# The order of the last steps of a sparse graph attention kernel: packing between other work, outputs and weighings swapped

**Profile.** How to read it: one execution, slowest core, us unless ns; L and a number is a source line. 1 busy time by engine, 2 the same in 40 slices (tenths; PEclk the granted TensorE clock), 3 DMA queues, 4 the chain that set the end, 5 groups by cost and what they waited for, 6 DMA issues and landing times.

```text
span 876.8 us, 11157 instructions
## 1 busy us (share of the span) xinstructions
PE 699.3 (80%) x3011; PEld 429.8 (49%) x3011; DVE 640.9 (73%) x2740; ACT 126.7 (14%) x467; POOL 526.5 (60%) x598
## 2 busy tenths in 40 slices
PE   2989999999855878878777687887778787787665
PEld 0656666666423544444544345554444454444354
DVE  4566665666525887979788797887879788799474
ACT  0223333333210101000010100000100010100000
POOL 4445555445375676676666666666676767666530
PEclk9999999999956999989999988989999899999868
DMA  8999999999997999999999999999999999999930
GB/s 317 420 414 417 418 410 421 420 417 412 424 402 263 362 402 379 383 409 383 401 381 387 392 379 403 375 402 380 372 404 380 403 384 403 381 383 408 409 108 34
DMA packets 63855, 329.82 MB, mean 376 GB/s; under 512 B 12795, under 2 KB 15560, under 8 KB 31024
## 3 DMA queue, kind: packets, MB, share of 16 engines
q1 hardware_dynamic: 43056, 286.28, 81.3%
q0 software_dynamic: 18432, 34.30, 10.8%
q10 hardware_dynamic: 2304, 8.52, 2.4%
HBM read 328.99 MB, written 16.91 MB: 394 GB/s over the span
## 4 chain that ended last, share of the span: by engine, by line
PE 40%; DVE 18%; issue 18%; DMA 16%; another core or an unknown queue 4%; POOL 2%; ACT 1%; SPq 1%; POOLq 0%; ACTq 0%
DMA adj_raw<-in_adj 13%; PE ps_words L400 11%; PE ps_agg L461 8%; PE ps_agg L381 6%; PE ps_two L381 6%; PE ps_two L400 3%; DVE att L930 3%; DVE cand L784 2%; DVE base L940 2%; PE ps_words L392 1%; DMA att<-in_x 1%; SPq L317 1%; PE ps_score L445 1%; DVE codes_rest L809 1%
## 5 line engine op out<-in xcount | busy, mean ns | idle before, releaser
L714 POOL DMA_INDIRECT att<-support_table,idx x384 | 412.6, 1074 | 205.9 <-issue 107.3
L461 PE MATMUL ps_agg<-att,ident 128*128 128x260 f32 x640 | 183.4, 442 | 41.8 <-DVE att L930 41.7
L400 PE MATMUL ps_words<-adj_raw,pack_w 128*128 128x512 fp8e4 x640 | 177.9, 415 | 13.8 <-DMA adj_raw<-in_adj 13.7
L461 PEld LDWEIGHTS ps_agg<-att,ident 128*128 128x128 f32 x640 | 136.6, 220 | 76.0 <-issue 51.5
L400 PEld LDWEIGHTS ps_words<-adj_raw,pack_w 128*128 128x128 bf16 x640 | 61.1, 104 | 107.5 <-issue 32.3
L400 PE MATMUL ps_two<-adj_raw,pack_w 128*128 128x512 fp8e4 x384 | 104.4, 418 | 8.8 <-DMA adj_raw<-in_adj 8.3
L930 DVE TENSOR_TENSOR att<-att 128x1536 f32<-128x1536 f32 x64 | 109.4, 1751 | 0.4 <-ACT att L622 0.4
L784 DVE MAX8 cand<-ps_words 128x8 f32<-128x128 f32 x320 | 67.2, 284 | 47.5 <-PE ps_words L400 47.5
L705 POOL COPY record<-att 128x8 f32<-128x8 f32 x64 | 14.3, 223 | 113.2 <-ACT att L566 113.2
L400 PEld LDWEIGHTS ps_two<-adj_raw,pack_w 128*128 128x128 bf16 x384 | 36.9, 106 | 67.4 <-issue 21.1
L381 PE MATMUL ps_agg<-w_all,hT 128*128 128x260 f32 x256 | 63.0, 389 | 4.1 <-ACT hT L562 4.1
(11 more groups left out here) (118 smaller groups left out, 773.3 us busy)
## 6 DMA issues: line engine op xcount, KB each, us to landing
adj_raw<-in_adj SPq DMA_DIRECT2D x256, 1024.0 KB
support_table<-att ACTq DMA_DIRECT2D x16, 520.0 KB, 8.4
att<-in_x SPq DMA_DIRECT2D x16, 512.0 KB, 7.5
out<-base SPq DMA_DIRECT2D x15, 512.0 KB
att<-support_table,idx POOLq DMA_INDIRECT x384
out<-base SPq DMA_DIRECT2D x4, 128.0 KB
w_all<-in_proj_wT SPq DMA_DIRECT2D x2, 128.0 KB, 5.6
w_all<-in_weight SPq DMA_DIRECT2D x2, 128.0 KB, 6.0
```

What stands on the lines that cost most here:

```text
L400: mm = nc.tensor.matmul(ps_words[buffer_of(t)][:, k * 512:(k + 1) * 512], pack_w[:, u * UT + s, :], adj_low[:, n % HELD, s, k * 512:(k + 1 ...
L461: mm = nc.tensor.matmul(ps_agg[:, b, 0:ROW], ident[:] if k < OWN else onehotT[:, g % RING, b], gathered[:, g % RING, b, k], start=(k == 0) ...
L714: pool.indirect_dma_start(gathered[:, g % RING, b, k, :], None, table, bass.IndirectOffsetOnAxis(idx[:, g % RING, b, k:k + 1], 0), bounds_ ...
```

**Starting point.**

- median of three runs: 870.88 us
- the profiled execution, its own time: 878.59 us
- its span in the trace: 876.8 us
- busy: TensorE / VectorE / GpSimd / ScalarE: 699.3 / 640.9 / 526.5 / 126.7 us
- mean granted TensorE clock, share of 2.4 GHz: 0.91
- DMA: 329.82 MB, mean 376 GB/s

**Computes.**

```
h = relu(layernorm(x))
support = (h @ weight) as 4 heads x 64
f1 = support . weight_u per head ; f2 = support . weight_v per head
s[i,j] = leaky_relu(f1[j] + f2[i], 0.2) * adj[i,j]
attn = softmax of s[i,:] over the j with s != 0, per head (zero row if there is none)
out = x + attn @ support + bias + h @ proj_w.T + proj_b
```

**Patch.** On TensorE the last tile's places and its first two units come right behind `offsets(30)`, ahead of `aggregate(28, 0)`; its third unit comes behind `aggregate(28, 1)`, and the fourth behind `edge_refs(29)`. `aggregate(28, 1)` and `aggregate(29, 1)` come ahead of `edge_refs` of groups 29 and 30. On VectorE `output(28, 1)` moves ahead of the last tile's `pick_words`, `output(29, 1)` ahead of `weigh(30)`, and `weigh(31)` ahead of `output(30, 1)`. No instruction is added or taken away.

```diff
             offsets(LATE)
+            pack_places(TILES - 1)
+            for u in range(UNITS // 2):
+                pack_unit(TILES - 1, u)
             aggregate(LATE - 2, 0)
             edge_records(LATE)
             row_scores(LATE - 1)
+            aggregate(LATE - 2, 1)
+            for u in range(UNITS // 2, UNITS - 1):
+                pack_unit(TILES - 1, u)
             edge_refs(LATE - 1)
-            pack_places(TILES - 1)
-            for u in range(UNITS):
-                pack_unit(TILES - 1, u)
-            aggregate(LATE - 2, 1)
+            pack_unit(TILES - 1, UNITS - 1)

             offsets(LATE + 1)
             aggregate(LATE - 1, 0)
             edge_records(LATE + 1)
             row_scores(LATE)
+            aggregate(LATE - 1, 1)
             edge_refs(LATE)
-            aggregate(LATE - 1, 1)

             aggregate(LATE, 0)
...
             row_maximum(LATE - 1)
             output(LATE - 2, 0)
             shift(LATE - 1)
+            output(LATE - 2, 1)
             picked = split_words(TILES - 1, 1, pick_words(TILES - 1, 0))
             list_own(LATE + 1, 1, 1)
-            output(LATE - 2, 1)
             weigh(LATE - 1)
...
             output(LATE - 1, 0)
             shift(LATE)
+            output(LATE - 1, 1)
             weigh(LATE)
-            output(LATE - 1, 1)
...
             shift(LATE + 1)
+            weigh(LATE + 1)
             output(LATE, 1)
-            weigh(LATE + 1)
             output(LATE + 1, 0)
             output(LATE + 1, 1)
```

**Forecast.** DMA fills until about 833 us, so only the tail can shorten, chiefly VectorE's 10.53 us stall before tile 63's pick. Sum 6.1 + 2.8 - 1.7 = 7.2 us, median 870.88 to 863.7 us, range 858.5 to 870.

**Effect.** The kernel now needs 0.92% less time.

The changed kernel takes 861.91 us (median of 13 runs, 860.12 to 866.51) against 870.85 us beside it (13 runs, 866.87 to 873.01). The ratio is 0.9908 with a 95% interval of 0.989 to 0.9926: 8.0 us less by the ratio (6.4 to 9.6), 8.9 us by the medians. Forecast were 7.2 us less. The profiled execution of after is its shortest, 860.12 us, with a span of 858.4 us. In its trace the lines from L589 on are three higher (L592 for L589, L787 for L784, L925 for L922, L933 for L930, L939 for L936).

The account below looks back on a forecast made before the run.

Parts of the forecast that it names:

- the tail: What comes from weigh(29) on: the moves at groups 30 and 31 together gain 2.8 us (3.2 less 0.4).
- The packing: Last tile's packing, output(28, 1) and shift(29): weigh(29) starts 6.1 us earlier, 4.9 by the earlier pick, 1.18 by the output.
- late counts in the new place: Second five gathers of group 31, about 830 to 837: TensorE's counts may come late, 0 to 4.3 us; 1.7 taken as loss.
- the whole forecast turns on which counts of the new order meet that: Gather stage: TensorE's counts late in a run of gathers seem to come only after it, 4.16 us late at tile 63.
- GpSimd's gap of about 1 us: Ahead of group 30's two spill gathers, listed about 820: GpSimd stands about 1 us, and nobody misses it.
- The slower rival: aggregate(28, 0)'s count also waits for the gathers, clear(31) starts at 830.2, weigh(29) 8.2 us later: 878.0 us; chance 0.08.
- The swap at group 30: aggregate(29, 1) ahead of edge_refs(30), output(29, 1) ahead of weigh(30): costs 0.4 us, from 0.9 gained to 4.5 lost.
- `weigh(31)`, 3.2 us gained: weigh(31) ahead of output(30, 1): aggregate(31, 0) starts 2.5 us earlier and may run 0.7 shorter; 3.2 gained (2.5 to 3.8).
- I take half, 0.7: aggregate(31, 0) straight behind other work may take 2.79 us instead of 4.08: up to 1.3 gained, half taken, 0.7.
- No late counts in the timed runs: Rival: in timed runs the old order too picks tile 63 at 826.0, gain 2.0 + 2.8 = 4.8 us, 866.1; chance 0.18.
- Half clock: Rival: aggregate(29, 1) and aggregate(30, 0) run at granted clock 0.50, the two swaps lose 2.0 us: 868.5 us; chance 0.12.

Follow-up runs that it names:

- before_again: The kernel before, unchanged, profiled a second time: one run of 871.11 us, span 869.4 us, against 878.59 us of the first profiled execution.
- the first execution: The profiled execution of the unchanged kernel before that the prediction read its stalls from: 878.59 us, against a median of 870.88 us.
- the filling: Unread matmuls put in TensorE's waits, order untouched: 41 in the kernel before, 864.36 us (ratio 0.9925); 40 in the changed kernel, 858.11 us (0.9852).
- the swap alone: Only aggregate(29, 1) ahead of edge_refs(30) and output(29, 1) ahead of weigh(30), against the kernel before: 872.53 us against 870.49, ratio 1.0029.
- `weigh(31)` alone: Only weigh(31) moved ahead of output(30, 1), against the kernel before: 864.86 us against 870.49, ratio 0.9941.

**Why the prediction was right, point by point.**

**The sum** came out (7.2 forecast, 8.0 measured by the ratio), and that was luck in part: the packing and its late counts were put at 4.4 and gave 3.0, the tail was put at 2.8 and gave 5.1, and the two errors nearly cancel. The order of the waits was right; the late counts, the first of the two reasons, were not there.

**The packing, 6.1 us**, and **late counts in the new place, 1.7 us**: together 4.4, measured 3.0 (1.5 to 4.6). The step that failed is "the whole forecast turns on which counts of the new order meet that". In the twelve traces behind the first none meets it, in the old order or the new one. The stall at 830.08 belonged to one execution of 878.59 us, longer than each of the 69 timed runs of before (865.25 to 874.68). The prediction saw that gap of 7.7 us and still read the stall as the kernel's. Against before_again, that execution loses 5.2 us by the end of tile 62's packing (809.0 against 803.8), about what the `shift` at 271.18 was already behind (5.6), and 2.4 us from there to `weigh(29)`; its tail is the same (37.58 and 37.75 us).

The estimate of the new order was good all the same: it put `weigh(29)` 21.2 us behind the packing of tile 62 (809.0 to 830.2), and after has 20.93 (805.33, which is 803.52 + 1.81 of its last unit, to 826.26). Wrong was what it was held against. By the traces, the part gains because TensorE now packs where it waited for `one_hot` before, 4.13 us in before_again, and because `edge_refs(29)` no longer stands ahead of the first two units; the two were not tested apart.

**GpSimd's gap of about 1 us** came: it stood 1.25 us ahead of the spill gathers at 817.65, and nobody waited for it. The slower rival, by the late count of `aggregate(28, 0)`, failed with its cause: `clear` started at 815.20, at the recorded end (815.16). The lines of after:

```profile
815.20 0.22 ACT L592 ACTIVATE att<-row_no 128x24 f32<-128x24 f32 x1 [8.89 <-PE ps_agg L461]
...
817.65 1.00 POOL L717 DMA_INDIRECT att<-support_table,idx  x1 [1.25 <-DVE idx L874]
```

**The swap at group 30, 0.4 us lost**: alone it lost 2.5 (1.1 to 3.9), within the 4.5 that I gave as its bound. The clock is the reason I gave for that bound, though there I had both aggregates slow; `aggregate(29, 1)` was fast, 2.88 us. Beside the other parts it was worth nothing that can be told (0.9945 against 0.9941, 0.9908 against 0.9902).

**`weigh(31)`, 3.2 us gained**: 5.1 measured. The mechanism was right, the term "I take half, 0.7" was mis-sized. `aggregate(31, 0)` straight behind other work took 2.8 to 3.1 us, behind 3.12 us of waiting 4.4 to 5.5; I had compared 2.79 with the 4.08 of the earlier trace rows.

**The rivals.** "No late counts in the timed runs", which I gave 0.18, was right in its mechanism and wrong in its price, 866.1. Its 2.0 us for the packing lie within the measured 1.5 to 4.6; what it lacks is in the tail, which it kept at 2.8 where the runs gave 5.1. The sentence of the Trainium skill (PSUM — Partial Sum Buffer, "Engine vs sequencer instructions") that I set against the trace, that an increment attached to a matmul fires on completion, agrees with before_again's 0.04 us and not with the first execution's 4.16. "Half clock" named the right resource with the wrong sign: the new order paid for the clock no more than the old one (the filling took 4.9 us off it, 6.5 off the old). The Trainium skill (TensorE: Matmul & The Clock Gate, "HAM oscillation — how this bites in real kernels") has bursts between waits fall back to the low clock; 0.50 behind 3.34 us of idle time in the swap alone agrees, but after's `aggregate(30, 0)`, behind 3.40 us of it, took 2.87 us at a granted clock of 1.00. In the kernel with both swaps and no packing, which has after's order from `aggregate(29, 0)` on, the same aggregate behind 3.33 us took 5.53 at 0.50. The length of the idle time alone didn't decide.

**What stays open** is why counts came late in that one execution. Its records also show the highest mean granted clock of all runs (0.910; before_again 0.884, the others at most 0.900), so it may be that the recorded ends of matmuls there are too early rather than the counts late; no run here tells the two apart. Early ends can't be all of it at 830: the pick went on at 830.08 and `clear` at 830.21, and between the packing that the one waits for and the end of `aggregate(28, 1)` that the other waits for lie 2.63 us of TensorE's work (825.92 to 828.55). Had the aggregate ended only at 830.2, the packing had still ended by 827.6, 2.5 us before the pick.

**What to carry to other kernels.**

Hold the profiled execution's own time against the timed runs before pricing a stall from it: one that is 7.7 us longer may have stalls that the median has not, and a second trace shows which. In a tail of short TensorE bursts between waits, price each burst at both clock levels, because an edit of the order moves the idle stretches and with them the slow burst, and one order can show different slow bursts in two executions. Where the waits can't be removed, unread matmuls in them were worth 6.5 us of 871 here, not far from the 8.0 of the whole reordering.

**What the hardware showed that I had not expected.**

- In one execution of thirteen that were profiled, counts of TensorE came 1.66 to 4.32 us behind the recorded ends of their matmuls in the places of the earlier trace rows, and 6.94 us at 271.18; in before_again a pick followed its matmul by 0.04 us.
- The same aggregate of twelve matmul records took 2.87 or 5.54 us by the granted clock, 1.00 or 0.50, and the clock held in one kernel and fell in another behind idle times of 3.40 and 3.34 us. With the same order up to it, `aggregate(29, 1)` took 5.54 us in before_again and 2.88 in `weigh(31)` alone.
- Some 40 unread matmuls on TensorE beside gathers, weighings and stores cost nothing that can be seen: from `weigh(29)` to the end, after with them has 28.65 us, the least of all traces.
